# A four-layer graph network: edge rows in another order, the last layer's grade chosen by masked copies in PSUM, residuals loaded a half step earlier

## The diff under test

Edge number g*512 + p*4 + t now lies on partition p of tile t of group g, so the four rows that a partition holds of a group are adjacent in DRAM and are stored as one piece of 2112 bytes instead of four of 528. Indices, types, weights and shares are laid out to match, and one sorted copy of the destinations is loaded beside them. Set-up tensors now lie in space that `kept` takes over later, and 26 steps are kept instead of 22. In the last layer the typed products of two tiles lie in a pair of PSUM banks; VectorE copies the second and then the third grade's product over the first one's, both tiles at once, where a mask says so, and ScalarE then multiplies by the share on the way out to SBUF. The node sums of the last layer use two PSUM banks instead of four, and the transposed edges two instead of one. The residual of step m+1 is loaded in the second half of step m instead of the first half of step m+1.

```diff
-RES_BODIES = 5
+RES_BODIES = 6
-    edge_groups = edge_rows[0:SLOTS, :].rearrange("(g t p) d -> g p t d", p=P, t=NG)
+    edge_groups = edge_rows[0:SLOTS, :].rearrange("(g p t) d -> g p t d", p=P, t=NG)
...
-        def typed_bank(j):
-            return (ps_edge_out[0], ps_edge_out[1], ps_edge_t[1], ps_edge_out[1])[j]
-        def mean_bank(g):
-            return (ps_node[0], ps_rows[0], ps_node[1], ps_rows[1])[g.slot(4)]
+        def typed_bank(j):
+            return ps_pairs[j // 2][:, GD * (j % 2):GD * (j % 2) + GRADES * D]
+        def typed_rows(h, t):
+            return ps_pairs[h][:, :].rearrange("p (j n) -> p j n", j=2)[:, :, t * D:(t + 1) * D]
...
 GpSimd, columns(l, k)
+                if l == LAYERS:
+                    pool.tensor_copy(taken[:, k.slot(4), :, :], grade[:, 1:GRADES, bass.ds(NG * k.n, NG)]
+                                     ).then_inc(s_taken, 1)
...
 VectorE
-                def grade_edges(k, t, tiles):
-                    for j in tiles:
-                        tile = NG * k.n + j
-                        if t == 1:
-                            dve.wait_ge(s_first, tile + 1)
-                        else:
-                            dve.wait_ge(s_graded, graded_before(k, j, tiles))
-                        msg_j = edge_out[:, k.slot(4), j, 0:D]
-                        dve.scalar_tensor_tensor(out=msg_j, in0=typed_bank(j)[:, t * D:(t + 1) * D],
-                                                 scalar=share[:, t, bass.ds(tile, 1)], in1=msg_j,
-                                                 op0=ALU.mult, op1=ALU.add).then_inc(s_graded, 1)
+                def take_grade(k, t, h):
+                    if t == 1:
+                        dve.wait_ge(s_taken, k.n + 1)
+                        dve.wait_ge(s_typed_p, pair(k, h) + 1)
+                    else:
+                        dve.wait_ge(s_second, pair(k, h) + 1)
+                    dve.sem_inc(s_idle, 1)
+                    mask = taken[:, k.slot(4), t - 1, 2 * h:2 * h + 2].bitcast(I32).unsqueeze(2).broadcast_to([P, 2, D])
+                    dve.copy_predicated(typed_rows(h, 0), mask, typed_rows(h, t)
+                                        ).then_inc(s_second if t == 1 else s_third, 1)
...
 TensorE, last layer
-                        pe.wait_ge(s_lnsum, nth(NGP + g.n, 4))
+                        pe.wait_ge(s_lnsum, nth(NGP + g.n, 2))
+                    if not (isinstance(k.n, int) and k.n == 0):
+                        pe.wait_ge(s_scaled, pair(k, tiles[0] // 2) - 1)
...
 ScalarE
-                def first_grade(l, k, tiles):
-                    for j in tiles:
-                        act.wait_ge(s_typed_p, tile + 1)
-                        act.wait_ge(s_edge_st[k.slot(4)], 16 * k.uses(4, EDGE_GROUPS, l))
-                        act.activation(edge_out[:, k.slot(4), j, 0:D], typed_bank(j)[:, 0:D], ACT.Copy,
-                                       scale=share[:, 0, bass.ds(tile, 1)]).then_inc(s_first, 1)
+                def scale_rows(l, k, h):
+                    act.wait_ge(s_third, pair(k, h) + 1)
+                    act.wait_ge(s_edge_st[k.slot(4)], 16 * k.uses(4, EDGE_GROUPS, l))
+                    for j in HALVES[h]:
+                        op = act.activation(edge_out[:, k.slot(4), j, 0:D], typed_bank(j)[:, 0:D], ACT.Copy,
+                                            scale=share[:, bass.ds(NG * k.n + j, 1)])
+                    op.then_inc(s_scaled, 1)
...
-                                load_residual(l, m)
+                                if l < LAYERS or isinstance(m.n, int) and m.n == RES_STEPS:
+                                    load_residual(l, m)
                             if b:
+                                if l == LAYERS:
+                                    load_residual(l, m.plus(1))
...
                             normalise(l, g.plus(-4))
-                            first_grade(l, m.plus(LEAD), tiles)
+                            if not (isinstance(m.n, int) and m.n == 0 and b == 0):
+                                scale_rows(l, m.plus(LEAD if b else LEAD - 1), 1 - b)
...
 by_tile, on the host
-        return _np.ascontiguousarray(padded(v, SLOTS, fill).reshape(EDGE_TILES, P).T)
+        return _np.ascontiguousarray(padded(v, SLOTS, fill).reshape(EDGE_GROUPS, P, NG).transpose(1, 0, 2)
+                                     ).reshape(P, EDGE_TILES)
```

More of the change, by code:

```diff
@@ L188, in first_halves, with pair @@
     return HALVES if l == LAYERS else (range(NG), range(0))
[L191 to L200, removed]
+def pair(k, h):
+    return (NG // 2) * k.n + h
 def first_group(m):
@@ L223, in walk, with gnn_kernel @@
         step(At(m // BODY, m % BODY, BODY))
-def gnn_kernel(nc, x, x_t, src, dst, dst_rows, dst_runs, etype, weight, w_rel, b_rel, w_root, w_typed, b_typed, out):
+def gnn_kernel(nc, x, x_t, src, dst, dst_sorted, dst_lanes, dst_rows, dst_runs, etype, weight, w_rel, b_rel, w_root, w_typed, b_typed, out):
     h_tabs = [x] + [nc.dram_tensor(f"h{l}", (ROWS, D), F32, kind="Internal").ap() for l in (1, 2, 3)] + [out]
@@ L265, in gnn_kernel @@
         typed_w = sb("typed_w", [P, GRADES, D])
-        rel_b = sb("rel_b", [P, LAYERS, D])
-        typed_b = sb("typed_b", [P, GRADES, D])
         ident = sb("ident", [P, P])
-        earlier = sb("earlier", [P, P])
-        zeros = sb("zeros", [P, EW])
         eps_col = sb("eps_col", [P, 1])
@@ L305, in gnn_kernel @@
         edge_t = sb("edge_t", [P, 2, GD])
+        taken = sb("taken", [P, 4, GRADES - 1, NG])
         edge_out = sb("edge_out", [P, 4, NG, EW])
-        typed_ring = sb("typed_ring", [P, GRADES * D])
         win = sb("win", [P, 4, NG, EW])
@@ L314, in gnn_kernel @@
         resid = sb("resid", [P, 2, 2 * NG, D])
-        pre = sb("pre", [P, 4, NG, D])
+        pre_flat = sb("pre", [P, 4 * NG * D])
+        pre = pre_flat[:, :].rearrange("p (b j d) -> p b j d", b=4, j=NG)
+        share_rows = pre_flat[0:EDGE_GROUPS, 0:GD].rearrange("g (p t) -> g p t", t=NG)
+        share_run = pre_flat[:, GD:GD + EDGE_TILES]
         ln_stats = sb("ln_stats", [P, 4, NG, 6])
@@ L324, in carve @@
         def carve(shape, dt=F32):
-            width = int(np.prod(shape[1:]))
+            width = int(np.prod(shape[1:])) // (2 if dt is BF16 else 1)
             view = kept[:, carved[0]:carved[0] + width]
@@ L333, in gnn_kernel @@
         scan = carve([P, EDGE_TILES])
+        src_node = carve([P, EDGE_TILES], I32)
+        src_lane = carve([P, EDGE_TILES], I32)
+        src_tile = carve([P, EDGE_TILES], I32)
+        dst_tab = carve([P, EDGE_TILES], I32)
+        type_tab = carve([P, EDGE_TILES], I32)
+        weight_tab = carve([P, EDGE_TILES])
+        rel_b = carve([P, LAYERS, D])
+        typed_b = carve([P, GRADES, D])
+        earlier = carve([P, P])
+        zeros = carve([P, EW])
+        pick_last = carve([P, P])
+        bias_part = carve([P, GRADES * D], BF16)
+        typed_ring = carve([P, GRADES * D])
         found_rows = carve([P, CUTS, P], I32)
+        sorted_i = carve([P, EDGE_TILES], I32)
+        sorted_f = carve([P, EDGE_TILES])
         order = carve([P, 2, EDGE_TILES], I32)
@@ L363, in gnn_kernel @@
         ps_edge_t = [pb(f"ps_edge_t{b}", [P, GD]) for b in range(2)]
-        ps_edge_out = [pb(f"ps_edge_out{b}", [P, GD]) for b in range(2)]
+        ps_pairs = [pb(f"ps_pair{h}", [P, 2 * GD]) for h in range(2)]
+        ps_edge_out = [ps_pairs[0][:, b * GD:(b + 1) * GD] for b in range(2)]
         ps_node = [pb(f"ps_node{b}", [P, GD]) for b in range(2)]
-        ps_rows = [pb(f"ps_rows{b}", [P, GD]) for b in range(2)]
+        ps_rows = [ps_pairs[1][:, b * GD:(b + 1) * GD] for b in range(2)]
         def typed_bank(j):
-            return (ps_edge_out[0], ps_edge_out[1], ps_edge_t[1], ps_edge_out[1])[j]
-        def mean_bank(g):
-            return (ps_node[0], ps_rows[0], ps_node[1], ps_rows[1])[g.slot(4)]
+            return ps_pairs[j // 2][:, GD * (j % 2):GD * (j % 2) + GRADES * D]
+        def typed_rows(h, t):
+            return ps_pairs[h][:, :].rearrange("p (j n) -> p j n", j=2)[:, :, t * D:(t + 1) * D]
         ps_t = ps_edge_t[0][:, 0:2 * D]
@@ L422, in gnn_kernel @@
         s_typed_p = sem("s_typed_p")
-        s_first = sem("s_first")
-        s_graded = sem("s_graded")
+        s_taken = sem("s_taken")
+        s_second = sem("s_second")
+        s_third = sem("s_third")
+        s_scaled = sem("s_scaled")
         s_bias = sem("s_bias")
@@ L454, in gnn_kernel @@
         s_idle = sem("s_idle")
-        INPUT_LOADS = 10
+        INPUT_LOADS = 11
         block = ctx.enter_context(nc.Block())
@@ L466, in _ @@
         def _(sp):
-            for to, of in ((src_node, src), (dst_tab, dst), (type_tab, etype), (weight_tab, weight)):
+            for to, of in ((src_node, src), (dst_tab, dst), (type_tab, etype), (weight_tab, weight), (sorted_i, dst_sorted)):
                 sp.dma_start(to[:, :], of).then_inc(s_in, 16)
@@ L497, in general @@
                         sp.wait_ge(s_turn, before + 1 + t)
```

(60 more changed lines are left out.)

18 lines of the change are left out of this document (1 added, 17 removed).

## The program it belongs to

```python
def conv(h, i):                                   # layers 0, 1, 2; relu after the first two
    msg = h[src] * edge_weight[:, None]
    agg = segment_sum(msg, dst, num_segments=50000)
    return agg @ W_rel[i] + b_rel[i] + h @ W_root[i]
x = layernorm(x + conv3(x))

src_feat = x[src]                                 # layer 3
group = clip(edge_types // 10, 0, 2)
msg = 0
for g in range(3):
    mask = (group == g)[:, None]
    msg = msg + mask * (src_feat @ W[g] + b[g])
out = segment_sum(msg, dst)
deg = maximum(segment_sum(ones, dst), 1)
x = layernorm(x + relu(out / deg[:, None]))
```

## The kernel as it stood

| | |
|---|---|
| runs | 1674.24, 1673.96 and 4149.97 us, median 1674.24 us |
| the profiled execution | 1655.89 us, span 1653.9 us, mean granted TensorE clock 0.909 |
| PE, PEld | 1267.3 us (77%), 891.7 us (54%) |
| VectorE (DVE) | 1051.6 us (64%) |
| ScalarE (ACT) | 734.0 us (44%) |
| GpSimd (POOL) | 840.8 us (51%) |
| DMA | 415.44 MB in 371216 packets, mean 251 GB/s |
| chain that ended last | DMA 31%, PE 18%, issue 16%, DVE 15%, POOL 8% |

### Profiler output for the unedited kernel

How to read it: one execution, slowest core, us unless ns; L and a number is a source line. 1 busy time by engine, 2 the same in 40 slices (tenths; PEclk the granted TensorE clock), 3 DMA queues, 4 the chain that set the end, 5 groups by cost and what they waited for, 6 DMA issues and landing times.

```text
span 1653.9 us, 37244 instructions
## 1 busy us (share of the span) xinstructions
PE 1267.3 (77%) x6474; PEld 891.7 (54%) x6474; DVE 1051.6 (64%) x4301; ACT 734.0 (44%) x1658; POOL 840.8 (51%) x1203
## 2 busy tenths in 40 slices
PE   0699999996499788884677576776588888787783
PEld 0588887785377666663444354454244444444443
DVE  5466655554256444442688877787289998776776
ACT  0244432221144312110477666667256666555555
POOL 4776656531677766523676645540655554444410
PEclk9899999999799899997899989888799999878885
DMA  2699999997588899995899999997356667666665
GB/s 61 161 304 305 302 324 342 351 354 259 143 245 250 239 327 364 348 347 185 226 297 300 294 299 330 326 340 247 84 154 191 183 200 207 201 198 199 199 181 181
DMA packets 371216, 415.44 MB, mean 251 GB/s; under 512 B 43789, under 2 KB 303570, under 8 KB 371124
## 3 DMA queue, kind: packets, MB, share of 16 engines
q10 hardware_dynamic: 165264, 277.95, 48.2%
q1 hardware_dynamic: 180548, 84.77, 20.5%
q0 software_dynamic: 25312, 51.78, 12.4%
HBM read 230.17 MB, written 184.16 MB: 251 GB/s over the span
## 4 chain that ended last, share of the span: by engine, by line
DMA 31%; PE 18%; issue 16%; DVE 15%; POOL 8%; SPq 5%; ACT 3%; DVEq 2%; ACTq 2%; POOLq 0%
DMA win<-edge_rows 9%; POOL gather_ring L634 7%; DMA resid<-h 6%; DVE ln_stats L1014 4%; DMA edge_rows<-gather_ring 4%; PE ps_node L1238 4%; PE ps_node L1231 4%; SPq L533 3%; DMA feat_t<-spill 3%; PE ps_rows L1261 3%; PE ps_edge_out L1209 3%; DMA edge_rows<-edge_out 3%; DVE edge_out L973 3%; DMA resid<-in_x 3%; DVE place L945 2%
## 5 line engine op out<-in xcount | busy, mean ns | idle before, releaser
L634 POOL DMA_INDIRECT gather_ring<-h,src_ring x588 | 566.4, 963 | 263.9 <-issue 144.3
L1238 PEld LDWEIGHTS ps_node<-place,win 128*128 128x128 f32 x1764 | 292.7, 198 | 243.8 <-DVE place L945 136.4
L1238 PE MATMUL ps_node<-place,win 128*128 128x171 f32 (+1 forms) x1764 | 324.4, 321 | 74.8 <-DVE place L945 73.7
L1387 ACT ACTIVATE next_t<-ps_node,rel_bt 128x512 f32<-128x512 f32 x294 | 200.1, 681 | 296.0 <-PE ps_node L1238 203.4
L945 DVE TENSOR_SCALAR place<-iota_row,rel_dst,win 128x171 f32<-128x171 f32 (+1 forms) x882 | 282.7, 375 | 0.3
L1231 PE MATMUL ps_node<-feat_t,root_w 128*128 128x512 f32 x412 | 227.1, 634 | 62.2 <-DMA feat_t<-spill 55.7
L922 DVE TENSOR_TENSOR rel_dst<-win,third_base 128x3 f32<-128x3 f32 x294 | 47.3, 161 | 339.7 <-DMA win<-edge_rows 337.1
L1441 ACT ACTIVATE rows<-pre,ln_shift,ln_rstd 128x128 f32<-128x128 f32 x608 | 249.1, 481 | 28.2 <-issue 19.3
L634 POOL DMA_INDIRECT gather_ring<-in_x,src_ring x196 | 186.7, 952 | 86.2 <-issue 46.5
L1261 PE MATMUL ps_rows<-rel_w,next_t 128*128 128x128 f32 x1568 | 211.5, 279 | 13.4 <-ACT next_t L1387 13.3
L1261 PEld LDWEIGHTS ps_rows<-rel_w,next_t 128*128 128x128 f32 x1568 | 199.1, 194 | 17.7 <-ACT next_t L1387 11.9
(11 more groups left out here) (123 smaller groups left out, 1440.8 us busy)
## 6 DMA issues: line engine op xcount, KB each, us to landing
h<-rows ACTq DMA_DIRECT2D x125, 512.0 KB
win<-edge_rows SPq DMA_DIRECT2D x882, 66.0 KB
spill<-next_t ACTq DMA_DIRECT2D x54, 512.0 KB
feat_t<-spill ACTq DMA_DIRECT2D x54, 512.0 KB
edge_rows<-edge_out ACTq DMA_DIRECT2D x98, 264.0 KB
edge_rows<-gather_ring ACTq DMA_DIRECT2D x98, 264.0 KB
feat_t<-in_x_t ACTq DMA_DIRECT2D x49, 512.0 KB
resid<-in_x ACTq DMA_DIRECT2D x49, 512.0 KB
```

Of the source, the lines that this page charges most:

```text
L634: pool.indirect_dma_start(out=gather_ring[:, k.slot(4), j, 0:D], out_offset=None, in_=h_tabs[l][:, :], in_offset=bass.IndirectOffsetOnAxis ...
L1238: op = pe.matmul(bank[:, lo:hi], rows_j[:, 0:D], place_j, start=False, stop=(j == kind.count - 1))
L1387: act.activation(next_t[:, g.slot(4), :], ps_node[b][:, :], func, bias=rel_bt[:, l:l + 1]).then_inc(s_next, 1)
```

## A guess before measuring

The prediction took VectorE to bound the last layer and full DMA engines the first three, with TensorE also busy in the first. 1674 less 55 us (last layer) and 28 us (DMA) gave 1591 us, between 1550 and 1640.

## Measured

New time over old: 0.9323, so faster.

| | before | after |
|---|---|---|
| median of 10 runs | 1674.1 us | 1562.93 us |
| ratio, 95% interval | | 0.9323 [0.928, 0.9366] |
| the profiled execution | 1655.89 us, span 1653.9 | 1559.38 us, span 1557.5 |
| first two layers, with the set-up | 767.8 us | 762.2 us |
| third layer | 393.0 us | 379.4 us |

What follows compares the result with a forecast made beforehand.

Steps and rivals of the forecast that it cites:

- VectorE sets the pace: Last layer: VectorE multiplying and adding two grades per edge tile was taken as the limit; the layer was to give 55 us.
- The copies' price: VectorE, last layer: 196 masked copies of 256 columns at about 460 ns replace 392 products; 30 us counted.
- The residual's wait: Last layer: VectorE idles 48.5 us for the residual's load; issued roughly 4 us earlier, 40 us of waits counted as gone.
- The step that failed: Last layer: ScalarE, TensorE and the copies' handover, close behind VectorE, were to take back some 15 us.
- The first three layers: DMA-full layers: fewer spills (26 us) and larger edge-row packets (30 us), only half of the 56 showing: 28 us.
- each packet saved: Edge-row stores: four 528-byte packets cost 120 ns, one of 2112 bytes about 95; 30 us over 18816 packets and 16 engines.
- The 8.4 MB of spills: First three layers: 16 fewer spill transfers of 0.5 MB, 26 us at 319 GB/s before halving.

## Afterwards

### Why the prediction was right, and where its terms were off

The forecast was 83 us less: 55 in the last layer (30 for VectorE's work and 40 for its waits for the residual, less 15 that other engines were to take back) and 28 in the three layers ahead. Measured were 111, and the profiled runs, 96 us apart, have 77 in the last layer and 19 ahead. The main cause is the one that was forecast: VectorE sets the pace of the last layer where no load holds it up, and the change takes work and a wait off it. The new grade scheme, masked copies in place of multiplied sums, gives most: with the old scheme put back into the changed kernel, it took 42 us more (30 to 53), 43 of them in the last layer by its profile. The early residual loads come next: on the kernel before, they alone gave 33 us (21 to 45). The larger stores are as much in size: with edge rows in pieces of 528 bytes again, the changed kernel took 32 us more (22 to 43).

- **VectorE sets the pace: right.** With each masked copy done twice, the 0.33 us that a copy holds the engine came back in full in the steps that load no residual (two copies, 3.71 to 4.38 us a group). In the steps that load one, a little over half came back; there VectorE waits for the windows of edge rows in part of the time, and these waits fell from 11.2 to 2.1 us. TensorE's long waits for VectorE before the products, 69.2 us, were a result of that pace and not a cause of their own: they are gone in the changed kernel, yet its time still follows VectorE's work.
- **The copies' price: nearly right.** 460 ns were estimated for a masked copy of 256 columns, and 425 measured. 30 us were counted for VectorE, and 0.34 to 0.38 us for each of 98 groups, some 36 us, were found, plus 7 us ahead of the first node group that this does not explain. The old scheme was put back together with its PSUM banks, so the copies' share of the 42 us was not measured apart from the banks'.
- **The residual's wait: right in direction, too large in size.** 40 us of waits were counted as gone. On the kernel before, the early loads took the wait from 49 to 2.2 us, but 16.7 us came back as waits for the windows of edge rows, and the last layer lost 29 us. In the changed kernel, late loads brought back a wait of 19.6 us and took 9.3 us of window waits away; the layer grew by 9 us, the time by 33 (18 to 48). So what stands behind this wait is another load. Why a late load waits less in the changed kernel than the 49 us before was not tried; the shorter queue of packets ahead of it is a guess.
- **The step that failed: who takes something back, and what the DMA is worth in the last layer.** ScalarE, TensorE and the copies' handover were to take back some 15 us. They take nothing that shows: in the layer TensorE waits 0.2 us for ScalarE before its products, and ScalarE, which does not set the pace, 11.0 us for the copies. What VectorE does wait for is the windows, 11.2 us. And the stores in larger pieces were counted for the first three layers alone: with 528-byte pieces again the last layer was 13 us longer. With 22 kept steps it was 8 us longer, of which only some 4 lie where the residual's loads differ, and these the forecast had counted with its waits. That the last layer was short by no more than 22 us is partly luck: the 40 us for the residual were 11 too many on the kernel before and 31 in the changed one, and stood in for the 15 us taken off and the 13 left out.
- **The first three layers: the sum was too large, and its split was wrong.** 28 us were counted, half of 56, about 15 for packets and 13 for spills; 19 were found. Some 8 ns of an engine's time were counted for each packet saved, and 10.1 were measured; the packets were worth 18 us there (12.5 in the third layer). The 8.4 MB of spills were worth 3.6 by stage, within what these layers vary. The first layer, where TensorE is busy 198 of 200 us, gained 2 us.

Undone one at a time, the early loads, the new grade scheme, the four more kept steps and the row order come to 20, 51, 11 and 31 us by profiled span, 113 together, against 96 between the kernels; by time to 33, 42, 29 and 32, 136 against 111. Some of each is so counted twice, as with the two waits that replace each other, or is the spread of the runs. The span lies within the interval of the time for all but the kept steps (11 against 16 to 41), whose worth stays open.

### What to carry to other kernels

Ask of an engine that looks 70 to 80% busy where its idle time lies: here one wait in half of the steps made VectorE look 71% busy, while in the other half it had little to spare (91% busy), so that less work and an earlier load both showed. What a removed wait is worth is seen only when the wait behind it is known: here a third of it came back as a wait for another load. Adding a copy of the suspected work is a cheap proof of the pace: where the time grows by the whole of it, the engine is the limit; where it grows by half, there is a second wait to find. When rows of a store can be made adjacent in DRAM by renumbering them on the host, do it: here the same bytes in a quarter of the pieces were worth about 2% of the kernel.

### What the runs showed that had not been expected

- Records of neighbouring VectorE operations overlap: a masked copy's record is 425 ns long, but the next operation starts 0.33 us after it. What a removed operation is worth is read from start to start, not from the mean.
- Joining four stored pieces of 528 bytes into one of 2112 saved 10.1 ns for each packet that vanished (47.6 us of 16 engines over 75264 packets), and 31 us of the span, also in a layer whose DMA share is 0.66 to 0.86. The Trainium skill, "DMA: Bandwidth & Descriptors", section "Why small descriptors are slow", counts about 3 bus cycles for each packet and 32 bytes of descriptor for each operation; no run here separates the two. It holds packing of descriptors into common packets worth it only up to 256 bytes. That is another thing than fewer descriptors; no run here packs any, and fewer, larger ones paid at 528 bytes.
- TensorE's granted clock in the steps that load their residual was 0.81 of full speed on the mean, where it was 81% busy and stood waiting for VectorE, and 0.97 after, at 91% busy. Over the last layer, a 128x384 product took 591 ns on the mean before in the two banks that three of four tiles used, 539 in the third, and 528 after.
- Two waits for loads replaced each other: with the residual loaded early, VectorE's waits for it fell by 46.8 us on the kernel before, and 16.7 us of waits for windows of edge rows appeared, where there had been none.
